# Layer 0's attention in an eight-unit cycle, its closing steps in quarters

## The diff under test

The sums with ones run two iterations after the sums with the values, no longer in the same one. Counted from a batch's first unit, the copy of the sums moves from iteration 8 to 10; the division, the split and the product with the output weight go in quarters of 128 columns, at 11, 13, 15, 17 (VectorE), 12, 14, 16, 18 (ScalarE, GpSimd behind it) and 15, 17, 19, 20 (TensorE, three matmuls each, one bank), where they were halves at 9 to 12 and 12 matmuls at 16; the addition to x moves from 17 to 20. The quotient has a buffer of its own (`a0`, two quarters), the ring of exponentials grows from seven to nine. The remainders of the first expert's four weight chunks go from VectorE to GpSimd, between its quarters. The turns of the norm and the gate take their banks from the scores' ring.

```diff
@@ -211,6 +211,8 @@
         wq = sb("wq0", [P, KT, D])
         wo_raw = sb("wo0_raw", [P, KT, D])
         wkv = sb("wkv0", [P, 2, KT, P])
+        p0_low = [sb(f"p0_{i}", [P, G0 * P]) for i in range(2)]
+        assert place[0] <= PHASE + 36 * HT * 4
         place[0] = PHASE + 36 * HT * 4
         k0T = [pair(f"k0T{i}", [P, HT]) for i in range(2)]
 
@@ -228,11 +230,12 @@
         bk = sb("bk0", [P, 1])
         bv = sb("bv0", [P, P])
         bo = sb("bo0", [P, D])
-        PR = 2 * GROUP - 1
-        p0 = [sb(f"p0_{i}", [P, G0 * P]) for i in range(PR)]
+        PR = 2 * GROUP + 1
+        p0 = p0_low + [sb(f"p0_{i}", [P, G0 * P]) for i in range(2, PR)]
         mx0 = [sb(f"mx0_{i}", [P, H0]) for i in range(2)]
         mT = [sb(f"m0T{i}", [H0, 2, P], F32R) for i in range(2)]
         num, den = (sb(q, [P, G0 * P]) for q in ("num", "den"))
+        a0 = sb("a0", [P, 2, P])
         preload = sb("preload", [P, 1])
         a0T = pair("a0T", [P, G0 * P])
         first_col = sb("first_col", [P, 2])
@@ -466,10 +469,25 @@
 
         LEAD_S, LEAD_T = 14, 2
         EXPERTS_FROM = UNITS0 // 2 + 4
-        LAG_Y = 9
         WARM = 32
         QUERY_AT = {KV0 + 2: 1, KV0 + 4: 2, LEAD_S + 5: 3}
-        HALVES0 = [slice(h * G0 * P // 2, (h + 1) * G0 * P // 2) for h in range(2)]
+        SUMS_LAG, DIVIDE_LAG, SPLIT_LAG, PRODUCT_LAGS, ADD_LAG = 10, 11, 12, (15, 17, 19, 20), 20
+
+        def batch_at(i, lag):
+            return (i - lag) // KV0 if (i - lag) % KV0 == 0 and 0 <= i - lag < UNITS0 else None
+
+        def quarter_at(i, lags):
+            for n in range(G0):
+                b = batch_at(i, lags[n])
+                if b is not None:
+                    return b, n
+            return None
+
+        def lags_from(lag):
+            return [lag + 2 * n for n in range(G0)]
+
+        def quarter(n):
+            return slice(n * P, (n + 1) * P)
 
         def keys_out(queue, half):
             for c in range(2):
@@ -653,30 +671,36 @@
                                            qst[b % RING0][0:QROWS + MROWS, kv, :, :], start=True, stop=True)
                 ins.then_inc(S["t0_mm"], 1)
 
-            def attend(g):
+            def attend(g, piece):
 
                 b, f = divmod(g, KV0 // GROUP)
                 if f == 0:
-                    banks.take(4, ("num", b), (S["sums0"], 2 * b + 2))
-                    banks.take(5, ("den", b), (S["sums0"], 2 * b + 1))
+                    if piece == "num":
+                        banks.take(4, ("num", b), (S["sums0"], 2 * b + 2))
+                    else:
+                        banks.take(5, ("den", b), (S["sums0"], 2 * b + 1))
                 pe.wait_ge(S["exp"], GROUP * (g + 1))
                 pe.wait_ge(S["vp"], b + 1)
-                flags = {"start": f == 0, "stop": f == KV0 // GROUP - 1}
                 for q in range(GROUP):
-                    rows, p = slice(VCOLS * q, VCOLS * (q + 1)), p0[(GROUP * g + q) % PR]
-                    nc.tensor.matmul(banks.of(("num", b))[rows, :], vp[b % 2][:, 2 * q + f, :], p[:, :], **flags)
-                for q in range(GROUP):
-                    rows, p = slice(VCOLS * q, VCOLS * (q + 1)), p0[(GROUP * g + q) % PR]
-                    nc.tensor.matmul(banks.of(("den", b))[rows, :], sum_cols[:, f, :], p[:, :],
-                                     **flags).then_inc(S["a0_mm"], 1)
-
-            def project_out(b):
-                ps = banks.take(next(yrs), ("y0", b), (S["y0_add"], b + 1))
-                pe.wait_ge(S["a0_lo"], 2 * b + 2)
+                    rows, cols = slice(VCOLS * q, VCOLS * (q + 1)), vp[b % 2][:, 2 * q + f, :]
+                    if piece == "den":
+                        cols = sum_cols[:, f, :]
+                    ins = nc.tensor.matmul(banks.of((piece, b))[rows, :], cols, p0[(GROUP * g + q) % PR][:, :],
+                                           start=(f == 0), stop=(f == KV0 // GROUP - 1))
+                    if piece == "den":
+                        ins.then_inc(S["a0_mm"], 1)
+
+            def project_out(b, n):
+                if n == 0:
+                    banks.take(next(yrs), ("y0", b), (S["y0_add"], b + 1))
+                ps = banks.of(("y0", b))
+                pe.wait_ge(S["a0_lo"], G0 * b + n + 1)
                 pe.wait_ge(S["wo0_lo"], KT)
-                mm_group(ps[:, :], [q for n in range(G0) for q in three(
-                    (a0T[0][:, n * P:(n + 1) * P], a0T[1][:, n * P:(n + 1) * P]),
-                    (wo[0][:, 2 * (n % 2) + n // 2, :], wo[1][:, 2 * (n % 2) + n // 2, :]))]).then_inc(S["y0_mm"], 1)
+                k = 2 * (n % 2) + n // 2
+                for t, (a, w) in enumerate(three((a0T[0][:, quarter(n)], a0T[1][:, quarter(n)]),
+                                                 (wo[0][:, k, :], wo[1][:, k, :]))):
+                    ins = nc.tensor.matmul(ps[:, :], a, w, start=(n == 0 and t == 0), stop=(n == G0 - 1 and t == 2))
+                ins.then_inc(S["y0_mm"], 1)
 
             pe.wait_ge(S["ld_consts"], 16)
             for _ in range(WARM):
@@ -694,7 +718,7 @@
                 norm_turn(1, k, n)
             keys(1, 5)
             query(1, 0, 7)
-            for i in range(-LEAD_S, UNITS0 + LAG_Y + 1):
+            for i in range(-LEAD_S, UNITS0 - KV0 + ADD_LAG + 1):
                 if i + LEAD_S < UNITS0:
                     scores(i + LEAD_S)
                 if 0 <= i + LEAD_T < UNITS0:
@@ -706,18 +730,20 @@
                     maxima(0)
                 if j in QUERY_AT:
                     query(1, QUERY_AT[j], 7)
-                if 0 < i <= UNITS0 and i % GROUP == 0:
-                    attend(i // GROUP - 1)
+                if GROUP <= i <= UNITS0 and i % GROUP == 0:
+                    attend(i // GROUP - 1, "num")
+                if GROUP <= i - 2 <= UNITS0 and (i - 2) % GROUP == 0:
+                    attend((i - 2) // GROUP - 1, "den")
                 b = of_batch(i, LEAD_S)
                 if b:
                     maxima(b)
                 before_experts(i, nothing, nothing,
-                               lambda j: norm_turn(2, j - 3, next(yrs)) if j >= 3 else None,
-                               lambda: tensor_gate(0, next(yrs)))
-                b = of_batch(i, 1 - LAG_Y)
-                if b is not None:
-                    project_out(b)
-            tensor_gate_turn(0, next(yrs))
+                               lambda j: norm_turn(2, j - 3, next(srs)) if j >= 3 else None,
+                               lambda: tensor_gate(0, next(srs)))
+                piece = quarter_at(i, PRODUCT_LAGS)
+                if piece:
+                    project_out(*piece)
+            tensor_gate_turn(0, next(srs))
 
         def scalar_attention0():
             def keys(half):
@@ -755,16 +781,15 @@
             def sums_out(b):
                 act.wait_ge(S["a0_mm"], KV0 * (b + 1))
                 if b:
-                    act.wait_ge(S["a0_lo"], 2 * b)
+                    act.wait_ge(S["a0_norm"], G0 * b)
                 for to, piece in ((den, "den"), (num, "num")):
                     nc.scalar.activation(to[:, :], banks.of((piece, b))[:, :], ACT.Copy).then_inc(S["sums0"], 1)
 
-            def attended(b):
+            def attended(b, n):
                 if b:
-                    act.wait_ge(S["y0_mm"], b)
-                for h, cols in enumerate(HALVES0):
-                    act.wait_ge(S["a0_norm"], 2 * b + h + 1)
-                    nc.scalar.activation(a0T[0][:, cols], num[:, cols], ACT.Copy).then_inc(S["a0_hi"], 1)
+                    act.wait_ge(S["y0_mm"], G0 * (b - 1) + n + 1)
+                act.wait_ge(S["a0_norm"], G0 * b + n + 1)
+                nc.scalar.activation(a0T[0][:, quarter(n)], a0[:, n % 2, :], ACT.Copy).then_inc(S["a0_hi"], 1)
 
             def norm(g, j):
                 if j == 1:
@@ -815,7 +840,7 @@
                 b = of_batch(i, LEAD_S)
                 if b:
                     maxima(b)
-                b = of_batch(i, 0)
+                b = batch_at(i, SUMS_LAG)
                 if b is not None:
                     sums_out(b)
                 if i == EXPERTS_FROM:
@@ -824,9 +849,9 @@
                     act.wait_ge(S["v0_mm"], B)
                 before_experts(i, scalar_expert_weight, scalar_gate_weights,
                                lambda j: norm(2, j), lambda: scalar_gate(0))
-                b = of_batch(i, -4)
-                if b is not None:
-                    attended(b)
+                piece = quarter_at(i, lags_from(SPLIT_LAG))
+                if piece:
+                    attended(*piece)
 
         def vector_attention0():
             def keys(half):
@@ -864,19 +889,17 @@
                     in1=mT[b % 2][:, 0, :].bitcast(F32), op0=ALU.mult, op1=ALU.subtract).then_inc(S["m0_lo"], 1)
 
 
-            def reciprocal(b, h):
-                cols = HALVES0[h]
+            def divide(b, n):
+                cols = quarter(n)
                 dve.wait_ge(S["sums0"], 2 * b + 1)
```

(49 more changed lines are left out.)

## What the kernel has to compute

```python
x = x + _L0_xattn_ref(_layernorm(x), ctx, ctx, Wq, bq, Wk, bk, Wv, bv, Wo, bo)
...
scores = einsum('bhgqd,bhkd->bhgqk', Q, K) * scale
w = softmax(scores, axis=-1)
y = einsum('bhgqk,bhkd->bhgqd', w, V)
return y.transpose(...).reshape(B, S, 512) @ Wo + bo
...
x = x + _L0_ffn_ref(_layernorm(x), gate_w, bias, Wg, Wu, Wd, Sg, Su, Sd)   # 16 experts, top 4, one shared
```

## Where the time went without the edit

| | us |
|---|---|
| median of three runs | 1264.64 |
| the profiled execution, its own time | 1267.23 |
| its span in the trace | 1265.7 |
| TensorE busy over the span | 1198.7 (95%) |
| VectorE busy over the span | 812.9 (64%) |
| ScalarE busy over the span | 670.3 (53%) |
| GpSimd busy over the span | 397.5 (31%) |

### Its profile

The page is one execution under the profiler, slowest core; times in us unless marked ns, Lnnn a source line. Parts: engine busy times, 40 slices in busy tenths (PEclk is TensorE's granted clock), DMA queues, the critical chain, the costliest instruction groups (busy, mean ns, idle before and its releaser), DMA issues.

```text
span 1265.7 us, 16506 instructions
## 1 busy us (share of the span) xinstructions
PE 1198.7 (95%) x5948; PEld 924.8 (73%) x5948; DVE 812.9 (64%) x1513; ACT 670.3 (53%) x1546; POOL 397.5 (31%) x463
## 2 busy tenths in 40 slices
PE   8988877999999999899999999998999999999997
PEld 5645545667777676688888888877888888888765
DVE  3456765777776676665666666774455666667857
ACT  2244453177777786344555555662445555556621
POOL 3401120457777774002232322230022323223200
PEclk9889888999999999899999999999999999999999
DMA  8563140396679866521121221120311212211101
GB/s 288 147 178 104 40 184 34 122 343 152 103 154 266 231 122 114 183 84 42 43 67 59 67 59 43 58 84 25 92 39 46 67 59 61 65 43 50 58 1 67
DMA packets 73328, 127.92 MB, mean 101 GB/s; under 512 B 12120, under 2 KB 31448, under 8 KB 70552
## 3 DMA queue, kind: packets, MB, share of 16 engines
q1 hardware_dynamic: 54528, 75.99, 19.5%
q0 software_dynamic: 17296, 48.26, 15.3%
q10 hardware_dynamic: 1424, 2.64, 0.6%
HBM read 150.37 MB, written 26.48 MB: 140 GB/s over the span
## 4 chain that ended last, share of the span: by engine, by line
PE 69%; DVE 9%; issue 7%; POOL 7%; DMA 4%; ACT 2%; SPq 2%; ACTq 0%; POOLq 0%; DVEq 0%
PE bank L463 51%; PE bank L1967 7%; PE bank L1943 4%; POOL moe L1562 4%; POOL xs L1551 2%; DVE den L870 1%; PE bank L667 1%; PE bank L2282 1%; PE bank L670 1%; DMA wf_raw<-in_wffn,weight_row 1%; POOL wf_raw L1541 1%; PE bank L636 1%; DMA x<-in_x 1%; DVE mx L855 1%; PE bank L651 1%
## 5 line engine op out<-in xcount | busy, mean ns | idle before, releaser
L1935 POOL TENSOR_SCALAR p<-p,mx 128x256 f32<-128x256 f32 x256 | 163.3, 654 | 522.9 <-DVE mx L1929 522.9
L1147 DVE TENSOR_TENSOR wf_lo<-wf_raw,wf_hi 128x512 fp32r<-128x512 f32 x192 | 124.4, 689 | 35.5 <-ACT wf_hi L1141 31.8
L1921 ACT ACTIVATE p<-bank,mx 128x256 f32<-128x256 f32 x256 | 118.0, 485 | 10.7 <-DVE mx L1911 10.6
L463 PE MATMUL bank<-xnA_hi,w1q_hi 128*128 128x512 f32 x288 | 118.8, 413 | 3.6 <-DVE xnA_lo L457 3.2
L1141 ACT ACTIVATE wf_hi<-wf_raw 128x512 fp32r<-128x512 f32 x192 | 110.2, 626 | 9.5 <-DMA wf_raw<-in_wffn,weight_row 9.3
L463 PE MATMUL bank<-xnA_hi,w1q_lo 128*128 128x512 f32 x288 | 114.8, 399 | 0.0
L463 PE MATMUL bank<-xnA_lo,w1q_hi 128*128 128x512 f32 x288 | 114.3, 397 | 0.0
L1950 ACT ACTIVATE p1T_hi<-bank 128x512 fp32r<-128x512 f32 x128 | 75.1, 596 | 65.7 <-PE bank L1943 65.7
L1875 ACT ACTIVATE q1T_hi<-bank 128x512 fp32r<-128x512 f32 x64 | 38.2, 597 | 131.9 <-PE bank L463 131.9
L463 PE MATMUL bank<-w1o_hi,a1T_hi 128*128 128x512 f32 x256 | 105.2, 411 | 0.1
L463 PE MATMUL bank<-wf_raw,zT 128*128 128x512 f32 x220 | 102.9, 593 | 2.2 <-DVE x L1221 1.3
(11 more groups left out here) (332 smaller groups left out, 2939.2 us busy)
## 6 DMA issues: line engine op xcount, KB each, us to landing
w_raw<-in_wq SPq DMA_DIRECT2D x64, 256.0 KB
w_raw<-in_wo SPq DMA_DIRECT2D x64, 256.0 KB
moe<-xn SPq DMA_DIRECT2D x2, 2304.0 KB, 11.8
returned<-moe SPq DMA_DIRECT2D x8, 512.0 KB, 7.2
q0st<-q_rows SPq DMA_DIRECT2D x14, 256.0 KB, 4.7
x<-in_x SPq DMA_DIRECT2D x8, 256.0 KB, 5.9
ctx<-in_ctxT SPq DMA_DIRECT2D x2, 1024.0 KB, 10.8
k0bd<-k_rows SPq DMA_DIRECT2D x16, 128.0 KB, 2.5
```

The source lines that it names most:

```text
L463: ins = nc.tensor.matmul(ps, a, b, start=(n == 0), stop=(n == len(pairs) - 1))
L1147: nc.vector.tensor_tensor(wf[m % 2][1][:, a, c, :], raw[m % STREAMS][:, a, c, :], wf[m % 2][0][:, a, c, :].bitcast(F32), ALU.subtract).the ...
L1921: ins = nc.scalar.activation(pr1[s % 2][:, h, :], banks.of(("s1", s, n))[:, hh * 2 * P:(hh + 1) * 2 * P], ACT.Exp, bias=m[:, UH + h:UH + h ...
L1935: ins = nc.gpsimd.tensor_scalar(pr1[s % 2][:, h, :], pr1[s % 2][:, h, :], m[:, 3 * UH + h:3 * UH + h + 1], 1.0, ALU.mult, ALU.mult)
```

## Timing with the edit

Run time stayed within half a per cent, down by 0.25%.

The changed kernel took 1260.68 us (median of 20 runs, 1255.89 to 1265.26) beside 1263.95 us for the kernel before (20 runs, 1260.35 to 1266.9). The ratio is 0.9975 with a 95% interval of 0.9965 to 0.9985: faster by about 3.2 us, between 1.9 and 4.4 us. The profiled execution has a span of 1261.2 us, 4.5 us under the 1265.7 us of before.

A forecast was written before the change was run, and what follows sets the result against it. The prediction took a ring of waits to bound each batch: TensorE waiting for the maxima's DMA, VectorE's maxima and the queries' DMA. Its terms, 6 - 3 + 4 + 2 = 9 us, gave 1256 us, range 1245 to 1267 us.

The forecast's parts named there:

- the loop of units: Between about 76 and 205 us: shorter waits for maxima 6 us, less 3 us for the queries' DMA, plus 2 us of clock.
- the last product: At the end of the loop: 5.47 us on the chain becomes a last quarter of about 1.4 us, 4 us less.
- The maxima's waits: TensorE's waits in the batches: most of the 12 us of waits for maxima shrink by half, 6 us.
- I give back 3 us for that: In the batches: the queries' DMA, 4.92 us on the chain, stays with less TensorE work to cover it, 3 us lost.
- its way to end slower: Queries' DMA sets the batch's pace: TensorE pauses 2 us longer in each of six batches, about 1272 us; slower had chance 0.16.
- the likeliest case: Whole kernel: faster by over 0.2%, chance 0.74, with 1256 us predicted and 3 us given back for the queries' DMA.
- Fewer pauses: TensorE's granted clock, near 0.89 between about 76 and 205 us, should stay higher, for another 2 us.
- it should reach the end: The whole 9 us lies ahead of the routing that the experts wait for, so the kernel should end at 1256 us.
- The weight remainders: VectorE loses four weight remainders, counted as nothing.

## Looking back

### Why the prediction was right on the direction and wrong on the size

The forecast was 1256 us, 8.6 us faster than 1264.64 us, in a range of 1245 to 1267 us; the measured 1260.68 us lie in that range, but the gain is 3.2 us (0.9975, 0.9965 to 0.9985), well under half of what was forecast. Of the 9 us in the forecast's sum, 5 us were to come from the loop of units and 4 us from the last product, with nothing lost between. In the traces, one execution of each kernel, the loop gave 2.4 us up to its last exponential, the divisions behind it took 2.5 us, and the last product gave 4.1 us.

**What made the kernel faster is the last product.** The changed kernel ends the last division at 195.63 us, the kernel before at 195.55 us; the last addition starts at 198.38 us against 202.44 us. With only the last batch's product made at once again, the last addition started at 202.34 us, and the kernel took 1262.01 us, no longer measurably faster than the kernel before (0.9993, 0.9971 to 1.0015). In the changed kernel with the queries' DMAs asked for ahead of the keys' the same edit cost 3.1 us (1252.44 to 1255.58 us). This term was forecast at 4 us and measured 4.1 us in the trace, in part by luck: it took the end for one quarter of the product behind the last division, 1.4 us long. In fact nine matmuls run end on end for 4.12 us, and the gain is that they start 2.7 us earlier and are three fewer.

**The maxima's waits shrank by the size forecast, in another way.** They were to halve, by 6 us, and fell from 12.1 to 6.3 us. The wait for VectorE went entirely (6.0 us). The maxima's DMA stayed in sum (6.1 and 6.3 us), because 5.2 us of it are one wait near the start, for a queue that was busy with other DMAs.

**The first step that failed is the queries' DMA: "I give back 3 us for that", set off in a sum against the 6 us for the maxima.** Its wait rose by 3.7 us, near the forecast, but a wait is not what it cost. The keys' loads wait until a batch's turned scores are done, and the queries' loads stand behind them in the queue. Eight DMAs, issued in turn and landing 5 us after the last one, so hold the next scores back for 8.6 us, in a ring: scores, work, turned scores, DMA, scores. In such a ring, shorter waits elsewhere don't come off the batch, and work that leaves the 8.6 us lengthens it. The change took half of the product out of that stretch; that this half is what lengthened it is read from the chain, and no run put it back. From the fourth to the seventh batch's maxima the changed kernel needs 47.9 us (47.3 and 48.2 us in two further kernels with the same loop), and the kernel before 45.5 us, in spite of the shorter waits for maxima. With the queries asked for ahead of the keys, the changed kernel needs 41.9 us there and ends at 1252.44 us, 8.2 us earlier. The kernel before takes 1261.52 us with the same order, 2.8 us earlier, with an interval that reaches no gain. So with a shorter round trip the change is worth 9.1 us, and with the longer one 3.2 us: it kept most of the gain from showing. That 9.1 us is so near the forecast's 9 us is chance, as the loop alone then leads by 8.8 us and the divisions behind it lose 4.1 us. The prediction had named the mechanism as its way to end slower, and priced it too low in the likeliest case.

**The clock didn't rise.** Fewer pauses were to give 2 us. From 97 to 160 us the granted clock is 0.89, where it was 0.92. TensorE still stands for 2.2 to 3.0 us in front of the queries in three batches. With the shorter round trip it was 0.97.

**The second step that failed is "it should reach the end", which put at nothing what lies between the loop and the routing.** From the end of the last exponential to the end of the last division the changed kernel needs 17.6 us and the kernel before 15.1 us, which takes the whole lead of 2.4 us. The trace gives two reasons. The seventh batch's last split waits on ScalarE behind the copy of the last sums and the gate's table load and sigmoid, and 1.6 us are lost up to that batch's addition. Behind it three quarters are left to divide, where a half was left, and 0.9 us more are lost. Putting that split first shortened the way from the last exponential to the last addition by 1.6 us in the trace, and the time by 0.1 us, within the noise; how much of the time is due to it stays open.

**The weight remainders were rightly counted as nothing much.** With them back on VectorE, in the changed kernel with the queries asked for ahead of the keys, the time was 1253.66 us against 1252.44 us, with overlapping intervals.

### What to carry to other kernels

Before adding up waits, look for the longest round trip that starts from the work and must land before the same work goes on; as the chain here reads, work inside it is free, and work that is moved out of it adds to the batch. Where loads stand in one queue, put first those whose buffer is already free, so that only the one that must wait stands behind its wait. That was worth 8.2 us where the round trip set the pace, and 2.8 us, hardly clear of the noise, where TensorE also waited for VectorE's maxima. A product that waits for a chain of small steps is worth cutting at the very end of a stage, where nothing else is left to fill the time: here it brought the last addition forward by 4.1 us. And follow a lead past the end of the loop, as the steps behind it can be longer than before, here by 2.5 us.

### What the runs showed of the hardware

Issuing was two fifths of the round trip. In the changed kernel eight small DMAs stood 0.37 to 0.53 us apart on one queue, 3.6 us from the last turned scores to the last issue, and the last then took 4.85 us to land. In one batch a single issue took 1.39 us. The same bytes in another order moved the end by 8.2 us. The keys' loads landed later behind the queries' loads than ahead of them: in a median of 4.5 us instead of 2.7 us (loads of 128 KB), and of 3.8 us instead of 2.5 us (64 KB).

Behind a wait for the queries TensorE ran slower. From 109.03 to 112.90 us the granted clock was 0.56, so for most of that time the lower of its two levels (half of full speed), and eight matmuls of the sums took 1.87 us; from 113.90 to 116.50 us it was 1.00, and eight of the same line took 0.99 us.
